# A modulated attention and expert block on eight cores: two weights on another DMA queue, their products moved ahead of the joint q and k weights, fewer dummy products

## The chip, the cores and the metric

One Trainium2 chip, all 8 cores (two dies of four), one launch. Each core works on 256 of the 2048 tokens with all the weights, and nothing passes between cores. The metric is the device time in microseconds (us) of the slowest core.

## The reference, cut to what matters

```python
mod = (silu(c) @ wmod).reshape(2, 6, 1, -1)          # shift, scale and gate, twice
sa, ca, ga, sb, cb, gb = ...                          # one row of 128 each, per batch
ga, gb = sign * max(abs, 0.25)
h = layernorm(x) * (1 + ca) + sa
x = x + ga * attn(h)      # 4 tokens a segment, 8 heads of 16
h = layernorm(x) * (1 + cb) + sb
x = x + gb * ffn(h)       # 8 experts, all computed, weighted by two softmaxes

# attn: q = (h @ proj_qk_w.T + b) @ wq.T + bq, k the same with wk, v with proj_v_w and wv;
# scores masked on the diagonal, softmax, weighted sum of v, out_proj
```

Everything is float32. x is (2, 1024, 128), an expert has weights of 128x512, 128x512 and 512x128.

## The kernel before, in words

Every engine has its own program, written out by hand, in one function `adaln_block`; semaphores order the engines (`x.then_inc(s, 1)`, `wait_ge(s, n)`). An engine runs its program strictly in that order, so an instruction that waits holds all that stands behind it. The 256 tokens of a core are two tiles (t = 0 and 1) of 128.

**First norm and joint weights.** SP issues the transfers: `x`, `attn_qk` (proj_qk_w beside wq and wk, 192 KB), `mod_a` (the columns of wmod for the shift sa and the scale ca, 128 KB). It then waits for `attn_qk_in` and `mod_a_in`, and only after that issues `attn_v`, `late` and the eight experts' weights. VectorE (DVE) sets a tile of zeros, `idle`, and TensorE (PE) multiplies it with itself (`warm(n, bank)`, L444: dummies whose results nobody reads) `WARM["start"]` = 8 times. TensorE then goes on in this order: the product of proj_qk_w with wq and wk, 256 columns (L550); the products of `mod_a` with silu(c), each with that one column repeated 128 times (L555); the transposes of the two normalized tiles `xn` (L561); the bias products (L563); two dummies; the products for q and k (L570, L571). ScalarE (ACT) copies the joint weights to `a_qkv` and forms h of tile 0 (L382); DVE forms `mods` (sa, 1 + ca) and h of tile 1 (L801).

**Attention** follows on TensorE with scores (L587), v (L594), the output weights scaled by the gate, the weighted values (L608) and the projection (L613).

**Second norm.** GpSimd (POOL) computes 1/sqrt(variance) of each tile (L286), DVE subtracts and scales (L833), TensorE transposes (L628), ACT forms h of tile 0 (L413) and DVE h of tile 1 (L838). Around it stand dummies: `WARM["x1"]` = 1, `WARM["x2"]` = 3 ahead of the first transpose, `WARM["h2"]` = 2 between the two.

**Experts.** TensorE then computes gate and up products pair by pair (L459, from expert 3 on in three passes of rounded parts, L464 to L466), the down products three pairs behind, and last the products of L453. ACT, DVE and POOL work beside it. A float32 product is recorded as two pieces, so 8 dummies are 16 pieces.

Of the kernel before, what the change touches and what calls it, by code (L numbers as in the profile page):

```python
# [23 lines left out]
F32 = mybir.dt.float32  # L24
F32R = mybir.dt.float32r
I32 = mybir.dt.int32
ACT = mybir.ActivationFunctionType
# [19 lines left out]
C_COL, QK_B, V_B, IN_BQ, IN_BK, IN_BV, OUT_B = range(7)  # L47
# [11 lines left out]
FIRST_SPLIT = 3  # L59
HI_AT = {0: 2, 1: 4, 2: 7, 3: 10, 4: 12, 5: 13, 6: 14}  # L60

WARM = {"start": 8, "h": 2, "k": 1, "x1": 1, "x2": 3, "h2": 2}

PE_AT = {"cwT": 4, "cwB": 5}

# [6 lines left out]
def adaln_block(nc, xs, mod_a, attn_qk, attn_v, late, experts, out_t):  # L72

    P = 128
    D = mod_a.shape[0]
# [16 lines left out]
    with ExitStack() as ctx:  # L92
        def sb(name, shape, dt=F32):
            return ctx.enter_context(nc.sbuf_tensor(name, shape, dt))

        def ps(name):
            return ctx.enter_context(nc.psum_tensor(name, [P, 512], F32))

        def sem(name):
            return ctx.enter_context(nc.semaphore(name))  # L100
# [6 lines left out]
        mod_a_sb = sb("mod_a_sb", [P, 2 * D])  # L107
# [7 lines left out]
        pick_r = sb("pick_r", [P, E, P], F32R)  # L115
        zero_one = sb("zero_one", [P, 2])
        minus_half = sb("minus_half", [P, TILES])
        idle = sb("idle", [P, P])

        c_exp = sb("c_exp", [P, 1])  # L120
        c_silu = sb("c_silu", [P, 1])
# [6 lines left out]
        a_qkv = sb("a_qkv", [P, 3 * D])  # L128
# [3 lines left out]
        out_b_rep = sb("out_b_rep", [P, P])  # L132
# [17 lines left out]
        x1 = sb("x1", [P, TILES, D])  # L150
# [15 lines left out]
        h2 = sb("h2", [P, N])  # L166
# [13 lines left out]
        u_ps = [ps("u0"), ps("u1")]  # L180
        e_ps = [ps("e0"), ps("e1")]
        m_ps = [ps("m0"), ps("m1")]
        joint_ps, out_w_ps = u_ps[0], u_ps[0]
        mod_a_ps, ga_ps, bias_v_ps, mod_b_ps = g_ps[1], g_ps[1], g_ps[1], u_ps[1]
        xT_ps = (u_ps[1], g_ps[0])
        bias_ps, q_ps, k_ps, score_ps, v_ps = m_ps[0], e_ps[1], e_ps[0], m_ps[1], m_ps[0]
# [6 lines left out]
        x_in, mod_a_in, attn_qk_in, attn_v_in, late_in = sem("x_in"), sem("mod_a_in"), sem("attn_qk_in"), sem("attn_v_in"), sem("late_in")  # L193
        w_in = [sem(f"w_in{e}") for e in range(E)]
        stored = sem("stored")

        idle_set, pool_link, dve_link = sem("idle_set"), sem("pool_link"), sem("dve_link")
        ident_set, head_set, small_set, pick_set = sem("ident_set"), sem("head_set"), sem("small_set"), sem("pick_set")
        c_exp_done, c_link, c_ready, mod_a_up, mod_a_ready, ga_up, ga_raw, mod_b_up, mod_b_raw, gate_ready, gb_ready, cb_ready = (
            sem("c_exp_done"), sem("c_link"), sem("c_ready"), sem("mod_a_up"), sem("mod_a_ready"), sem("ga_up"), sem("ga_raw"),  # L200
            sem("mod_b_up"), sem("mod_b_raw"), sem("gate_ready"), sem("gb_ready"), sem("cb_ready"))
        a_qk_up, a_qk_ready, a_v_up, a_v_ready, bias_up, bias_ready, bias_v_up, b_v_ready, out_w_up, out_w_ready = (
            sem("a_qk_up"), sem("a_qk_ready"), sem("a_v_up"), sem("a_v_ready"), sem("bias_up"), sem("bias_ready"),
            sem("bias_v_up"), sem("b_v_ready"), sem("out_w_up"), sem("out_w_ready"))

        stats_done, moments_done, var_ready, rstd_ready, xn_ready, xT_up, h_by_act, h_by_dve, h_wrapped = (
# [17 lines left out]
        def tile(t):  # L224
            return slice(t * P, (t + 1) * P)

        def col(i):
            return x[:, N + i:N + i + 1]

        def wide(bank, i):  # L230
            return bank[:, i * P:(i + 1) * P]
# [6 lines left out]
        qk_w, in_wT_qk = attn_qk_sb[:, 0:D], attn_qk_sb[:, D:3 * D]  # L238
# [27 lines left out]
        @block.sync  # L266
        def _(sp):
            sp.dma_start(x[:, :], xs).then_inc(x_in, 16)
            sp.dma_start(attn_qk_sb[:, :], attn_qk).then_inc(attn_qk_in, 16)
            sp.dma_start(mod_a_sb[:, :], mod_a).then_inc(mod_a_in, 16)  # L270
            sp.wait_ge(attn_qk_in, 16)
            sp.wait_ge(mod_a_in, 16)
            sp.dma_start(attn_v_sb[:, :], attn_v).then_inc(attn_v_in, 16)
            sp.dma_start(late_sb[:, :], late).then_inc(late_in, 16)
            for e in range(E):
                sp.dma_start(w_raw[:, e, :, :].rearrange("p m f -> p (m f)"), experts[e]).then_inc(w_in[e], 16)
            sp.wait_ge(out_done, 1)
            sp.dma_start(out_t[:, tile(0)], acc[:, tile(0)]).then_inc(stored, 16)
            sp.wait_ge(stored, 32)

        @block.gpsimd
        def _(pool):
# [41 lines left out]
            pool.wait_ge(ga_raw, 1)  # L324
            then(gate(GA))
            pool.wait_ge(ident_set, 1)
            pool.tensor_tensor(out_b_rep[:, :], idle[:, :], col(OUT_B).to_broadcast([P, P]), ALU.add)
            pool.tensor_tensor(ga_diag[:, :], ident[:, :], gates[:, 0:1].to_broadcast([P, D]), ALU.mult).then_inc(gate_ready, 1)
            for t in range(TILES):
                rstd_of(slice(t, t + 1), 2 + t)  # L330
# [20 lines left out]
        def _(act):  # L351
# [20 lines left out]
                act.activation(silu_g[:, p % 2, :], g_ps[p % 2][:, :], ACT.Silu).then_inc(silu_done, 1)  # L372

            act.preload_act_table(ACT.Exp)
            act.wait_ge(x_in, 16)
            act.activation(c_exp[:, :], col(C_COL), ACT.Exp, scale=-1.0).then_inc(c_exp_done, 1)

            act.wait_ge(a_qk_up, 1)
            act.activation(a_qkv[:, 0:2 * D], joint_ps[:, 0:2 * D], ACT.Copy).then_inc(a_qk_ready, 1)
            act.wait_ge(mod_a_ready, 1)  # L380
            act.wait_ge(xT_up, 1)
            act.activation(hT[:, tile(0)], xT_ps[0][:, 0:P], ACT.Identity, scale=mods[:, CA:CA + 1], bias=mods[:, SA:SA + 1]).then_inc(h_by_act, 1)  # L382
# [31 lines left out]
            for p in range(PAIRS):  # L414
# [8 lines left out]
                i = p - PE_AT["cwB"]  # L423
# [16 lines left out]
        @block.tensor  # L440
        def _(pe):
            def warm(n, bank):
                for _ in range(n):
                    pe.matmul(bank[:, 0:P], idle[:, :], idle[:, :], start=True, stop=True)  # L444

            def down_last():

# [95 lines left out]
                                 p % PAIRS_E == 0 and c == 0, p % PAIRS_E == PAIRS_E - 1 and c == 1)  # L543
                last.then_inc(down_up, 1)

            pe.wait_ge(idle_set, 1)
            warm(WARM["start"], m_ps[1])

            pe.wait_ge(attn_qk_in, 16)
            pe.matmul(joint_ps[:, 0:2 * D], qk_w, in_wT_qk, start=True, stop=True).then_inc(a_qk_up, 1)  # L550

            pe.wait_ge(c_ready, 1)
            pe.wait_ge(mod_a_in, 16)
            for i in (SA, CA):
                last = pe.matmul(wide(mod_a_ps, i), mod_a_sb[:, tile(i)], c_silu[:, :].to_broadcast([P, P]), start=True, stop=True)  # L555
            last.then_inc(mod_a_up, 1)

            pe.wait_ge(ident_set, 1)
            for t in range(TILES):
# [2 lines left out]
            for i in range(2):  # L562
                last = pe.matmul(wide(bias_ps, i), in_wT_qk[:, tile(i)], col(QK_B).to_broadcast([P, P]), start=True, stop=True)  # L563
            last.then_inc(bias_up, 1)
            warm(WARM["h"], m_ps[1])

            pe.wait_ge(h_by_act, 1)
            pe.wait_ge(h_by_dve, 1)
            pe.wait_ge(a_qk_ready, 1)
            pe.matmul(q_ps[:, 0:N], a_qkv[:, tile(0)], hT[:, 0:N], start=True, stop=True).then_inc(q_up, 1)  # L570
            pe.matmul(k_ps[:, 0:N], a_qkv[:, tile(1)], hT[:, 0:N], start=True, stop=True).then_inc(k_up, 1)  # L571

            pe.wait_ge(attn_v_in, 16)
# [4 lines left out]

            pe.matmul(joint_ps[:, 2 * D:3 * D], v_w, in_wT_v, start=True, stop=True).then_inc(a_v_up, 1)
            warm(WARM["k"], m_ps[1])  # L580

            pe.wait_ge(head_set, 1)
            for key, needs in ((1, 1), (0, 2), (2, 4)):
                for t in range(TILES):
                    pe.wait_ge(prod_done, needs + int(key == 0 and t == 1))
                    at = (t * KEYS + key_slots[t][key]) * HEADS * SPREAD
                    last = pe.matmul(score_ps[:, at:at + HEADS * SPREAD], prod[:, key, tile(t)], head_of[:, :], start=True, stop=True)  # L587
# [5 lines left out]
            for slot, b in enumerate(v_blocks):  # L593
                last = pe.matmul(wide(v_ps, slot), hT[:, b * STEP:b * STEP + P], a_qkv[:, 2 * D:3 * D], start=True, stop=True)  # L594
# [10 lines left out]
            for t in range(TILES):  # L605
                pe.wait_ge(pv_done, t + 1)
                for slot in range(KEYS):
                    last = pe.matmul(oT_ps[t][:, 0:P], pv[:, t, slot, :], ident[:, :], start=slot == 0, stop=slot == KEYS - 1)  # L608
# [7 lines left out]
            for slot, i in enumerate((GB, SB, CB)):  # L616
                last = pe.matmul(wide(mod_b_ps, slot), late_w[i], c_silu[:, :].to_broadcast([P, P]), start=True, stop=True)
            last.then_inc(mod_b_up, 1)
            warm(WARM["x1"], score_ps)
            pe.wait_ge(x1_ready, TILES)  # L620
            for t in range(TILES):
                last = pe.transpose(x1T_ps[:, tile(t)], x1[:, t, :], ident[:, :])
            last.then_inc(x1T_up, 1)
            warm(WARM["x2"], score_ps)

            for t in range(TILES):
                pe.wait_ge(x2_ready, t + 1)
                pe.transpose(x2T_ps[t][:, 0:P], xn[:, t, :], ident[:, :]).then_inc(x2T_up, 1)  # L628
                if t == 0:
                    warm(WARM["h2"], u_ps[0])  # L630
            for p in range(IN_PARTS + LAG):
# [7 lines left out]
                i = p - PE_AT["cwB"]  # L639
                if 0 <= i < E // 2:  # L640
# [5 lines left out]
                    for c in range(2):  # L646
                        last = pe.matmul(m_ps[(i + 1) % 2][:, c * N:(c + 1) * N], pick_r[:, 2 * i + c, :], cwT[:, :], start=True, stop=True)
# [5 lines left out]
                if p == PE_AT["cwT"]:  # L653
                    pe.wait_ge(cw_ready, 1)
                    for t in range(TILES):
                        last = pe.transpose(m_ps[0][0:2 * E, tile(t)], cw_parts[:, t, :].bitcast(F32), ident[:, :])
# [4 lines left out]
        def _(dve):  # L661
# [112 lines left out]
                    dve.scalar_tensor_tensor(out=acc[:, tile(t)], in0=last_ps[t], scalar=gates[:, GB:GB + 1], in1=acc[:, tile(t)],  # L774
                                             op0=ALU.mult, op1=ALU.add).then_inc(out_done, 1)

            dve.memset(idle[:, :], 0.0).then_inc(idle_set, 1)  # L777
            dve.memset(cwT[:, :].bitcast(F32), 0.0).then_inc(cwT_cleared, 1)

            dve.wait_ge(x_in, 16)  # L780
# [15 lines left out]
            dve.wait_ge(mod_a_up, 1)  # L796
            dve.wait_ge(small_set, 1)
            dve.tensor_tensor(mods[:, :], mod_a_ps[:, 0:2 * P:P], zero_one[:, :], ALU.add).then_inc(mod_a_ready, 1)
            dve.wait_ge(mod_a_ready, 1)
            dve.wait_ge(xT_up, 2)  # L800
            dve.tensor_scalar(hT[:, tile(1)], xT_ps[1][:, 0:P], mods[:, CA:CA + 1], mods[:, SA:SA + 1], ALU.mult, ALU.add).then_inc(h_by_dve, 1)  # L801
# [101 lines left out]
```

## Time and profile before

| | us |
|---|---|
| median of 3 runs | 61.79 |
| lowest and highest | 61.42, 62.05 |
| the profiled execution, slowest core with what lies around its span | 62.07 |
| its span on the slowest core (core 1) | 60.4 |
| spans of the eight cores | 59.5 to 60.4 |
| TensorE busy with products, share of the span | 93% |
| VectorE, ScalarE, GpSimd busy | 56%, 52%, 54% |

The span is from a core's first to its last instruction; the device time is 1.67 us longer (62.07 less 60.4). Times of rows are us from the span's start, on core 1 unless another is named. In the chain of waits each row is a stretch in which the named work held up the end; in the order of time a row is one or more instructions, and the end of a TensorE row is modelled.

### The profile page before, as it was taken

How to read it: one execution, taken by the hardware profiler on the slowest of the kernel's cores; microseconds unless marked ns; L12 is line 12 of the kernel's file. 1: busy time of each engine (PE TensorE's matmuls, PEld its weight loads, DVE VectorE, ACT ScalarE, POOL GpSimd, SP SyncE). 2: the span in 40 equal slices, each digit the busy share in tenths (PEclk: the TensorE clock that was granted, in tenths of full speed). 3: DMA queues.
4: the chain of work that ended last, by engine and by line, in shares of the span. 5: the costliest groups of instructions: out<-in, count | busy, mean ns of one | idle time of the engine just before them, and what ended most of it. 6: DMA issues, size and time to landing. Idle time of an engine off the chain costs nothing.

```text
span 60.4 us, 1143 instructions; the slowest of 8 cores (59.5 to 60.4 us)
## 1 busy us (share of the span) xinstructions
PE 56.2 (93%) x390; PEld 53.0 (88%) x390; DVE 33.5 (56%) x95; ACT 31.6 (52%) x63; POOL 32.5 (54%) x52
## 2 busy tenths in 40 slices
PE   2999999989998999999999999999999999999930
PEld 2997999979797988888889999999999999999910
DVE  2054319292864089987034529646868759754720
ACT  4401533193233389998299797674646744621000
POOL 4964914700193000005999999999999990431000
PEclk9999999999999999999999999999999999999999
DMA  0761768999999999997200000000000000000011
GB/s 0 187 84 35 220 122 200 297 350 309 289 366 324 326 326 301 350 343 277 94 0 0 11 5 0 0 0 0 0 5 0 0 0 0 11 0 0 0 43 43
DMA packets 2166, 7.43 MB, mean 123 GB/s; under 512 B 240, under 2 KB 1008, under 8 KB 2160
## 3 DMA queue, kind: packets, MB, share of 16 engines
q1 hardware_dynamic: 2016, 7.29, 39.4%
q10 hardware_dynamic: 144, 0.07, 0.4%
q8 instruction: 3, 0.05, 0.3%
q14 instruction: 3, 0.02, 0.2%
HBM read 7.22 MB, written 0.13 MB: 122 GB/s over the span
## 4 chain that ended last, share of the span: by engine, by line
PE 88%; DVE 4%; issue 1%; ACT 1%; ACTq 0%; DVEq 0%
PE g L459 9%; PE m L444 9%; PE u L459 9%; PE e L459 9%; PE g L466 4%; PE u L466 4%; PE u L465 4%; PE g L465 4%; PE u L464 4%; PE g L464 4%; PE e L466 3%; PE e L465 3%; PE e L464 3%; PE m L453 3%; PE g L608 3%; PE m L587 3%
## 5 line engine op out<-in xcount | busy, mean ns | idle before, releaser
L253 POOL TENSOR_TENSOR w_lo<-w_raw,w_hi 128x512 fp32r<-128x512 f32 x14 | 17.6, 1285 | 9.0 <-DVE h_lo L859 9.0
L372 ACT ACTIVATE silu_g<-g 128x512 f32<-128x512 f32 x16 | 9.5, 592 | 4.8 <-PE g L466 2.5
L359 ACT ACTIVATE w_hi<-w_raw 128x512 fp32r<-128x512 f32 x14 | 8.3, 621 | 0.7 <-DMA w_raw<-experts 0.5
L752 DVE TENSOR_TENSOR act_f<-silu_g,u 128x512 f32<-128x512 f32 x8 | 5.5, 686 | 4.7 <-issue 2.8
L757 DVE TENSOR_TENSOR act_lo<-u,act_hi 128x512 fp32r<-128x512 f32 x8 | 5.5, 692 | 4.3 <-ACT act_hi L366 4.3
L444 PE MATMUL m<-idle 128*128 128x128 f32 x30 | 6.0, 358 | 1.1 <-DVE idle L777 1.1
L366 ACT ACTIVATE act_hi<-u 128x512 fp32r<-128x512 f32 x8 | 4.8, 598 | 3.9 <-DVE u L752 3.9
L459 PE MATMUL g<-h,w_raw 128*128 128x256 f32 (+1 forms) x28 | 6.5, 355 | 0.2 <-ACT h L413 0.2
L752 DVE TENSOR_TENSOR u<-silu_g,u 128x512 f32<-128x512 f32 x8 | 5.6, 696 | 1.8 <-PE u L466 1.5
L459 PE MATMUL u<-h,w_raw 128*128 128x256 f32 (+1 forms) x28 | 6.4, 349 | 0.0
L444 PEld LDWEIGHTS m<-idle 128*128 128x128 f32 x30 | 5.4, 265 | 1.1 <-DVE idle L777 1.1
L464 PE MATMUL g<-h_hi,w_lo 128*128 128x256 f32 x20 | 6.3, 317 | 0.0
L262 POOL TENSOR_TENSOR acc<-acc,part 128x256 f32<-128x256 f32 x6 | 4.4, 739 | 3.5 <-DVE part L766 3.4
L459 PE MATMUL e<-act_f,w_raw 128*128 128x256 f32 x24 | 6.2, 378 | 0.0
L466 PE MATMUL g<-h_lo,w_hi 128*128 128x256 f32 x20 | 5.6, 280 | 0.0
L465 PE MATMUL g<-h_hi,w_hi 128*128 128x256 f32 x20 | 5.6, 279 | 0.0
L459 PEld LDWEIGHTS g<-h,w_raw 128*128 128x128 f32 x28 | 4.7, 190 | 0.8 <-issue 0.4
L459 PEld LDWEIGHTS u<-h,w_raw 128*128 128x128 f32 x28 | 4.9, 191 | 0.5
L459 PEld LDWEIGHTS e<-act_f,w_raw 128*128 128x128 f32 x24 | 4.3, 190 | 0.4
L286 POOL TENSOR_TENSOR rstd<-var_eps,minus_half 128x1 f32<-128x1 f32 (+1 forms) x3 | 1.8, 616 | 5.1 <-DVE var_eps L681 5.0
L466 PE MATMUL e<-act_lo,w_hi 128*128 128x256 f32 x16 | 4.5, 280 | 0.0
L466 PE MATMUL u<-h_lo,w_hi 128*128 128x256 f32 x16 | 4.5, 279 | 0.0
(163 smaller groups left out, 128.3 us busy)
## 6 DMA issues: line engine op xcount, KB each, us to landing
w_raw<-experts SPq DMA_DIRECT2D x8, 768.0 KB, 14.6
late_sb<-late SPq DMA_DIRECT2D x1, 264.0 KB, 2.8
attn_qk_sb<-attn_qk SPq DMA_DIRECT2D x1, 192.0 KB, 2.5
attn_v_sb<-attn_v SPq DMA_DIRECT2D x1, 192.0 KB, 2.5
x<-xs SPq DMA_DIRECT2D x1, 132.0 KB, 2.1
mod_a_sb<-mod_a SPq DMA_DIRECT2D x1, 128.0 KB, 3.6
out_t<-acc SPq DMA_DIRECT2D x1, 64.0 KB, 1.6
out_t<-acc ACTq DMA_DIRECT2D x1, 64.0 KB, 1.7
```

The costliest lines, as they stand in the source:

```text
L253: eng.tensor_tensor(w_lo[:, e - FIRST_SPLIT, m, :], w_raw[:, e, m, :], w_hi[:, e - FIRST_SPLIT, m, :].bitcast(F32), ALU.subtract).then_inc ...
L262: return eng.tensor_tensor(acc[:, :], acc[:, :], part[:, e % 2, :], ALU.add)
L359: act.activation(w_hi[:, e - FIRST_SPLIT, m, :], w_raw[:, e, m, :], ACT.Copy).then_inc(w_hi_done, 1)
L366: act.activation(act_hi[:, p % RING, :], u_ps[p % 2][:, :], ACT.Copy).then_inc(hi_done, 1)
L372: act.activation(silu_g[:, p % 2, :], g_ps[p % 2][:, :], ACT.Silu).then_inc(silu_done, 1)
L444: pe.matmul(bank[:, 0:P], idle[:, :], idle[:, :], start=True, stop=True)
L459: return pe.matmul(out, w_raw[:, e, m, tile(chunk)], moving, start=first, stop=end)
L464: pe.matmul(out, w_lo[:, e - FIRST_SPLIT, m, tile(chunk)], hi, start=first, stop=False)
L465: pe.matmul(out, w_hi[:, e - FIRST_SPLIT, m, tile(chunk)], hi, start=False, stop=False)
L466: return pe.matmul(out, w_hi[:, e - FIRST_SPLIT, m, tile(chunk)], lo, start=False, stop=end)
L752: dve.tensor_tensor(out, silu_g[:, p % 2, :], u_ps[p % 2][:, :], ALU.mult).then_inc(act_done, 1)
L757: dve.tensor_tensor(act_lo[:, p % RING, :], u_ps[p % 2][:, :], act_hi[:, p % RING, :].bitcast(F32), ALU.subtract).then_inc(lo_done, 1)
```

## The change: what it does

- `mod_a` is issued by ACT on its own queue, behind its table load and a wait for `small_set` (a semaphore that POOL raises after its two one-column memsets L309 and L310), instead of third on SP's queue. SP's wait for both transfers stays.
- The products with `mod_a` come ahead of the joint weights, and take 4 columns each instead of 128.
- The joint product is two products, q's into the bank u0 and k's into e0. ACT copies q's half, and DVE copies k's half between `mods` and its half of h. Each of the two later products waits for its own half.
- The dummies at the start are 7 instead of 8, after the transpose of x1 (`x2`) 1 instead of 3, between the second norm's transposes (`h2`) 1 instead of 2.
- The dummies multiply a constant zero column, read 128 times, instead of the tile `idle`. DVE's memset of `idle` and TensorE's wait for it are gone; POOL's addition of `out_b` reads the same constant.

```diff
-WARM = {"start": 8, "h": 2, "k": 1, "x1": 1, "x2": 3, "h2": 2}
+WARM = {"start": 7, "h": 2, "k": 1, "x1": 1, "x2": 1, "h2": 1}
...
-        joint_ps, out_w_ps = u_ps[0], u_ps[0]
+        joint_ps, joint_k_ps, out_w_ps = u_ps[0], e_ps[0], u_ps[0]
...
             sp.dma_start(attn_qk_sb[:, :], attn_qk).then_inc(attn_qk_in, 16)
-            sp.dma_start(mod_a_sb[:, :], mod_a).then_inc(mod_a_in, 16)
             sp.wait_ge(attn_qk_in, 16)
...
-            pool.tensor_tensor(out_b_rep[:, :], idle[:, :], col(OUT_B).to_broadcast([P, P]), ALU.add)
+            pool.tensor_tensor(out_b_rep[:, :], nc.const_aps.tensor(0.0, [P, P], F32), col(OUT_B).to_broadcast([P, P]), ALU.add)
...
             act.preload_act_table(ACT.Exp)
+            act.wait_ge(small_set, 1)
+            act.dma_start(mod_a_sb[:, :], mod_a).then_inc(mod_a_in, 16)
             act.wait_ge(x_in, 16)
...
-            act.wait_ge(a_qk_up, 1)
-            act.activation(a_qkv[:, 0:2 * D], joint_ps[:, 0:2 * D], ACT.Copy).then_inc(a_qk_ready, 1)
+            act.wait_ge(a_q_up, 1)
+            act.activation(a_qkv[:, 0:D], joint_ps[:, 0:D], ACT.Copy).then_inc(a_q_ready, 1)
...
             def warm(n, bank):
+                zeros = nc.const_aps.tensor(0.0, [P, P], F32)
                 for _ in range(n):
-                    pe.matmul(bank[:, 0:P], idle[:, :], idle[:, :], start=True, stop=True)
+                    pe.matmul(bank[:, 0:P], zeros, zeros, start=True, stop=True)
...
-            pe.wait_ge(idle_set, 1)
             warm(WARM["start"], m_ps[1])
...
-                last = pe.matmul(wide(mod_a_ps, i), mod_a_sb[:, tile(i)], c_silu[:, :].to_broadcast([P, P]), start=True, stop=True)
+                last = pe.matmul(mod_a_ps[:, i * P:i * P + 4], mod_a_sb[:, tile(i)], c_silu[:, :].to_broadcast([P, 4]), start=True, stop=True)
...
-            pe.wait_ge(a_qk_ready, 1)
+            pe.wait_ge(a_q_ready, 1)
             pe.matmul(q_ps[:, 0:N], a_qkv[:, tile(0)], hT[:, 0:N], start=True, stop=True).then_inc(q_up, 1)
+            pe.wait_ge(a_k_ready, 1)
...
-            dve.memset(idle[:, :], 0.0).then_inc(idle_set, 1)
...
+            dve.wait_ge(a_k_up, 1)
+            dve.tensor_copy(a_qkv[:, D:2 * D], joint_k_ps[:, 0:D]).then_inc(a_k_ready, 1)
             dve.wait_ge(mod_a_ready, 1)
```

TensorE from its start to the q product, before (a name is the first letter of a PSUM bank, `<-` what is read, then partitions and columns):

```order
1 L444 MATMUL m<-idle 128x128 x8
2 L550 MATMUL u<-attn_qk_sb 128x256
3 L555 MATMUL g<-c_silu,mod_a_sb 128x128 x2
4 L561 MATMUL u<-ident,xn 128x128
5 L561 MATMUL g<-ident,xn 128x128
6 L563 MATMUL m<-x,attn_qk_sb 128x128 x2
7 L444 MATMUL m<-idle 128x128 x2
8 L570 MATMUL e<-hT,a_qkv 128x256
```

The same place now:

```order
1 L445 MATMUL m<-const-float32-0.0 128x128 x7
2 L552 MATMUL g<-c_silu,mod_a_sb 128x4 x2
3 L556 MATMUL u<-attn_qk_sb 128x128
4 L557 MATMUL e<-attn_qk_sb 128x128
5 L562 MATMUL u<-ident,xn 128x128
6 L562 MATMUL g<-ident,xn 128x128
7 L564 MATMUL m<-x,attn_qk_sb 128x128 x2
8 L445 MATMUL m<-const-float32-0.0 128x128 x2
9 L571 MATMUL e<-hT,a_qkv 128x256
```

The joint weights moved behind the products with `mod_a`, in two halves, and nothing else changed its place.

DVE around h of tile 1 in the first norm, now:

```order
8 L796 TENSOR_SCALAR xn<-x,moments,rstd 128x128 x2
9 L799 TENSOR_TENSOR mods<-g,zero_one 128x2
10 L801 COPY a_qkv<-e 128x128
11 L804 TENSOR_SCALAR hT<-g,mods 128x128
12 L807 TENSOR_TENSOR b_qk<-m,x 128x2
```

The copy (L801) is new; the rows around it stood one behind the other before.

TensorE from the transpose of x1 to the first expert products, now:

```order
26 L624 MATMUL e<-ident,x 128x128 x2
27 L445 MATMUL m<-const-float32-0.0 128x128
28 L630 MATMUL m<-ident,xn 128x128
29 L445 MATMUL u<-const-float32-0.0 128x128
30 L630 MATMUL g<-ident,xn 128x128
31 L460 MATMUL g<-h,w_raw 128x128 x2
```

Row 27 was three dummies and row 29 two.

## Rows read from the trace of the kernel before

**Rows 1.** Spans and mean granted clock, cores 1 and 7.

```profile
core 1: 60.4 us, clock 1.000
...
core 7: 59.5 us, clock 1.000
```

**Rows 2.** Chain of waits, core 1, front: start us, us, what.

```profile
1.11 3.78 PE m L444 x16
4.89 0.85 PE u L550 x2
5.74 0.85 PE g L555 x4
6.59 0.21 PE u L561
...
7.02 0.59 PE m L563 x4
7.61 0.45 PE m L444 x4
```

**Rows 3.** TensorE of core 7 in order of time: start us, us.

```profile
5.53 0.66 PE L555 MATMUL g<-c_silu,mod_a_sb 128*128 128x128 f32 x4
...
7.14 0.60 PE L570 MATMUL e<-hT,a_qkv 128*128 128x256 f32 x2
```

**Rows 4.** TensorE of core 3 in order of time.

```profile
5.27 0.70 PE L550 MATMUL u<-attn_qk_sb 128*128 128x256 f32 x2 [0.58 <-DMA attn_qk_sb<-attn_qk]
```

**Rows 5.** Issues on SP's queue, core 1: start us, us of issuing.

```profile
1.69 0.42 SPq L270 DMA_DIRECT2D mod_a_sb<-mod_a  x1
5.33 0.33 SPq L273 DMA_DIRECT2D attn_v_sb<-attn_v  x1
```

**Rows 6.** DMA issues of core 1: KB each, median us to landing.

```profile
attn_qk_sb<-attn_qk SPq DMA_DIRECT2D x1, 192.0 KB, 2.5
...
x<-xs SPq DMA_DIRECT2D x1, 132.0 KB, 2.1
mod_a_sb<-mod_a SPq DMA_DIRECT2D x1, 128.0 KB, 3.6
```

**Rows 7.** Core 1 by windows: engines, PEclk, DMA share, GB/s.

```profile
3.00:4.00 1.00, 1.00 (x6) 1.00 (x6) 0.88 (x8) 0.12 (x1) 0.41 (x2) 1.00 1.03 131
4.00:5.00 1.00, 1.00 (x6) 1.00 (x5) 0.26 (x1) 0.00 (x0) 0.71 (x1) 1.00 0.17 57
```

**Rows 8.** All engines of core 1 in order of time, first microseconds.

```profile
0.79 1.28 ACT L374 ACT_TABLE_LOAD   x1 [0.79 <-PEq L896]
...
0.89 0.17 DVE L777 MEMSET idle<- 128x128 f32 x1 [0.89 <-PEq L896]
...
1.54 0.10 POOL L310 MEMSET zero_one<- 128x1 f32 x1
...
4.74 0.60 DVE L795 TENSOR_SCALAR xn<-x,moments,rstd 128x128 f32<-128x128 f32 x2 [0.86 <-POOL rstd L286]
...
7.89 0.60 PE L570 MATMUL e<-hT,a_qkv 128*128 128x256 f32 x2
```

**Rows 9.** The same, core 1, second norm.

```profile
17.07 0.35 DVE L833 TENSOR_SCALAR xn<-x,moments,rstd 128x128 f32<-128x128 f32 x1 [0.15 <-POOL rstd L286]
...
17.83 0.27 PE L628 MATMUL m<-ident,xn 128*128 128x128 f32 x1
...
18.22 0.46 ACT L413 ACTIVATE h<-m,raw_mods,cb_one 128x128 f32<-128x128 f32 x1 [1.01 <-PE m L628]
...
18.38 0.27 PE L628 MATMUL g<-ident,xn 128*128 128x128 f32 x1
...
18.80 0.41 DVE L838 TENSOR_SCALAR h<-g,cb_one,raw_mods 128x128 f32<-128x128 f32 x1 [0.79 <-PE g L628]
18.82 0.68 PE L459 MATMUL g<-h,w_raw 128*128 128x128 f32 x4 [0.17 <-ACT h L413]
```

**Rows 10.** The same, core 1, products with 16 columns.

```profile
20.84 0.35 PE m L505 x4
```

More of the change, by code:

```diff
@@ L117, in adaln_block @@
         minus_half = sb("minus_half", [P, TILES])
-        idle = sb("idle", [P, P])
         c_exp = sb("c_exp", [P, 1])
@@ L195, in adaln_block @@
         stored = sem("stored")
-        idle_set, pool_link, dve_link = sem("idle_set"), sem("pool_link"), sem("dve_link")
+        pool_link, dve_link = sem("pool_link"), sem("dve_link")
         ident_set, head_set, small_set, pick_set = sem("ident_set"), sem("head_set"), sem("small_set"), sem("pick_set")
@@ L201, in adaln_block @@
             sem("mod_b_up"), sem("mod_b_raw"), sem("gate_ready"), sem("gb_ready"), sem("cb_ready"))
-        a_qk_up, a_qk_ready, a_v_up, a_v_ready, bias_up, bias_ready, bias_v_up, b_v_ready, out_w_up, out_w_ready = (
-            sem("a_qk_up"), sem("a_qk_ready"), sem("a_v_up"), sem("a_v_ready"), sem("bias_up"), sem("bias_ready"),
+        a_q_up, a_k_up, a_q_ready, a_k_ready, a_v_up, a_v_ready, bias_up, bias_ready, bias_v_up, b_v_ready, out_w_up, out_w_ready = (
+            sem("a_q_up"), sem("a_k_up"), sem("a_q_ready"), sem("a_k_ready"), sem("a_v_up"), sem("a_v_ready"), sem("bias_up"), sem("bias_ready"),
             sem("bias_v_up"), sem("b_v_ready"), sem("out_w_up"), sem("out_w_ready"))
@@ L544, in down_split @@
                 last.then_inc(down_up, 1)
-            pe.wait_ge(idle_set, 1)
             warm(WARM["start"], m_ps[1])
-            pe.wait_ge(attn_qk_in, 16)
-            pe.matmul(joint_ps[:, 0:2 * D], qk_w, in_wT_qk, start=True, stop=True).then_inc(a_qk_up, 1)
             pe.wait_ge(c_ready, 1)
@@ L554, in _ @@
             for i in (SA, CA):
-                last = pe.matmul(wide(mod_a_ps, i), mod_a_sb[:, tile(i)], c_silu[:, :].to_broadcast([P, P]), start=True, stop=True)
+                last = pe.matmul(mod_a_ps[:, i * P:i * P + 4], mod_a_sb[:, tile(i)], c_silu[:, :].to_broadcast([P, 4]), start=True, stop=True)
             last.then_inc(mod_a_up, 1)
+            pe.wait_ge(attn_qk_in, 16)
+            pe.matmul(joint_ps[:, 0:D], qk_w, in_wT_qk[:, 0:D], start=True, stop=True).then_inc(a_q_up, 1)
+            pe.matmul(joint_k_ps[:, 0:D], qk_w, in_wT_qk[:, D:2 * D], start=True, stop=True).then_inc(a_k_up, 1)
             pe.wait_ge(ident_set, 1)
```

## The prediction

> **What bounds the kernel now.** I read the spans of the cores first, then the chain of waits on the slowest, then both norms in order of time. The profiled execution took 62.07 us, its span 60.4, so 1.67 lies around the span. TensorE is busy for 93% of the span, and from the first expert products at 18.82 [rows 9] it has nearly no gap to the end. So what can be won lies ahead of that, and everything won there should reach the end. A comparison of cores supports this. Core 7 starts its q product at 7.14 and core 1 at 7.89 [rows 3, 8], 0.75 later, and the spans differ by 0.9 [rows 1]. A delay at the q product comes out at the end at least in full.
>
> Now the front on core 1, in the chain [rows 2]. It is TensorE alone, row behind row from 1.11 to the q product at 7.61 + 0.45 = 8.06 (this view places work 0.17 later than the view in order of time, 7.89 [rows 8]; I stay with the chain's times). The reader is to look at what one piece costs. Four pieces of the `mod_a` products take 0.85, which is 0.213 each. Four dummies at 7.61 take 0.45, 0.113 each, for the same 128 columns. The pieces of the beginning run at half the pace of the later ones: 1.2 GHz, then 2.4. The column of the granted clock reads 1.00 all along [rows 1, 7], so the durations decide. When does the pace change? The four bias pieces take 0.59: with n at the lower pace, 0.213n + 0.111(4 - n) = 0.59 gives n = 1.4, so at 7.02 + 1.4 x 0.213 = 7.3. On core 7 the four `mod_a` pieces, which begin at 5.53, are already shorter: from 5.53 to the next product is 0.50, since the row of 0.66 ends with a tail of some 0.16. The same sum gives n = 0.5 and a change near 5.6, or 5.8 in the chain's times [rows 3]. The cores change pace at different moments, and those that change late end last: 1.5 us later costs 0.75 at q and 0.9 at the end, 0.5 to 0.6 us for each us.
>
> That gives a handy rule for a late core. If A is when q would start with every piece slow and S when the pace changes, q starts at (A + S)/2, as what is left after S runs twice as fast. Before: A = 4.89 + 0.85 + 0.85 + 0.42 (two transposes) + 0.85 + 0.85 = 8.71, S = 7.33, so 8.02, where the trace has 8.06. **Of every microsecond taken out of the front a late core gets only half**, unless S moves too.
>
> **The change, the front.** The end of the start dummies: without the wait for `idle` TensorE starts with the others, between 0.79 and 0.89 [rows 8] instead of 1.11, so 0.22 to 0.32 earlier, taken as 0.25; one dummy less is 2 x 0.213 = 0.43. They end at 4.89 - 0.68 = 4.21. Next come the `mod_a` products, which need the transfer. Before it was issued at 1.69 and landed 3.6 later, at 5.3, where SP's next issue stands at 5.33 [rows 5, 6]. Now ACT issues it behind `zero_one`, set at 1.54 + 0.10 [rows 8], so at about 1.7 if the issue does not wait for the table load, and at 2.07 if it does (0.79 + 1.28 [rows 8]). How long it flies no row shows for this place. The nearest rows: `x`, first on its queue and as large (132 KB), took 2.1; `attn_qk`, behind `x`, 2.5; `mod_a` third on that queue 3.6 [rows 6]. The 16 engines are full from 3 to 4 at only 131 GB/s, and at 0.17 from 4 to 5 [rows 7], so what competes is over soon after 4. That bounds the landing: 1.7 + 2.1 = 3.8 and 1.7 + 3.6 = 5.3. I take the middle, 4.5. A TensorE that comes out of a wait loses some pipeline: the first 16 dummies took 3.78 for 16 x 0.213 = 3.41, so 0.37, and I use landing + 0.4 = 4.9 (not earlier than 4.21).
>
> The price of the four pieces with 4 columns is unknown at the slow pace. At the fast one, pieces of 16 columns take 0.35 / 4 = 0.09 [rows 10], which is what the weight load costs. So 0.35 for four if that doesn't depend on the pace, 0.7 if it doubles; I take 0.6. Joint product in two halves: 0.85 as before. Then 0.42, 0.85 and 0.85 unchanged. A = 4.9 + 0.6 + 0.85 + 0.42 + 0.85 + 0.85 = 8.47. If S stays at 7.33, q starts at 7.90; if S comes 0.25 earlier with TensorE's start, at 7.78. That is 0.12 to 0.24 earlier by the rule's own 8.02, so **0.2 us in the front**. With a landing at 3.8 the wait is gone: A = 7.78, q at 7.43 to 7.56, a gain of 0.46 to 0.59. With 5.3, A = 9.27, q at 8.18 to 8.30, a loss of 0.16 to 0.28.
>
> Others in the front. DVE's new copy has 128 columns of PSUM; h of tile 0 from PSUM costs ACT 0.46, h of tile 1 0.41 [rows 9], so 0.3 to 0.4. Behind it DVE queues h of tile 1, for which q waits. It is covered: k's half is up two transposes (0.42) before the second tile, and after that stand four bias pieces and four dummies on TensorE (0.9 to 1.7), more than the 0.5 that h needs. If `attn_qk` landed late the joint product and all behind it would wait: core 3 had it land at 5.2, and TensorE stood idle for 0.58 [rows 4]. Then core 3 gains only the time of the `mod_a` pieces that now come before. The transposes can't come before `xn`, 4.74 + 0.60 = 5.34 [rows 8]; by my sum they come at 6.35, so nothing is lost there. SP issues `attn_v`, `late` and the experts as much earlier as the transfer lands, which nobody waits for afterwards. Memset, `out_b` and the split of the copies: nothing, each lies beside TensorE.
>
> What if a second queue is no second path? The row shows only that the third transfer of one queue took 1.1 us longer than the second [rows 6]. The Trainium skill, DMA: Bandwidth & Descriptors, section Issuing engines are not separate DMA queues, says that transfers from all issuing engines run on the same 16 engines and interleave, and that a second issuer saves only the time of issuing. By that rule the landing stays at 5.3, the front loses 0.2, and the total below is 61.7 instead of 61.3; the full engines between 3 and 4 [rows 7] speak for it, the nearly empty ones after 4 against.
>
> **The change, second norm.** `xn` of tile 0 is ready at 17.07 + 0.35 = 17.42, yet its transpose is at 17.83 [rows 9]: six pieces of dummies (from 17.16, 0.11 each) stand before it. With one dummy (two pieces, done about 17.4) it starts at about 17.5. Out of a wait a first piece takes 0.07 more (0.68 against 0.61 for four), so ACT's h of tile 0, on which the experts' first product waits, comes 0.33 - 0.07 = 0.26 earlier: 0.25. Bounds: 0.15 if the weight load wakes up slowly, 0.33 without a loss. The second transpose (18.38) moves too, and DVE's h of tile 1 (18.80 + 0.41) is needed only after eight pieces of tile 0, 0.9 behind 18.82. The removed dummies cost something only if the pace falls.
>
> Sum: 0.2 + 0.25 = 0.45 us off. From the profiled 62.07 that is 61.6; the profiled execution lies 0.28 above the median of the runs shown, so against 61.79 it is **61.3**. With the bounds 60.9 (0.59 + 0.33 off) to 61.9 (0.28 lost, 0.15 won).
>
> **The rivals.** *Late landing*: above, 61.7; for it the shared engines, against it the short flight of `x`. *Early landing*: near 4.0, 61.0; for it `x` with 2.1, against it the traffic of `attn_qk` at the same moment. *The pace changes later* (the other side). The change takes work off TensorE early on: it idles from 4.21 to the landing, and pieces of 4 columns stream next to nothing. If on one core of eight the pace therefore rises later, that core sets the time, at 0.5 to 0.6 us for each us. At a delay of 0.8 us (0.45 / 0.55) the gain is gone; with 2.5 us it is 0.9 slower, 62.7. For it: the gap is new on every core. Against it: core 3 idled 0.58 before its joint product and changed pace soon after, as its two pieces of 256 columns took 0.70 in all [rows 4]. The Trainium skill, TensorE: Matmul & The Clock Gate, section The HAM clock gate, says that 1.2 GHz is the default and sustained activity releases it; here the dummies come before the change of pace on all cores looked at, which agrees. *The pace falls in the second norm*: the same from the other end, with the dense expert products at half pace, 1 us and more; no row shows a fall, even in the waits of attention.
>
> **How the numbers follow.** Forecast 0.48; late landing 0.14; early landing 0.2; later pace 0.14; fall in the second norm 0.04. About 1% (0.6 us) is what a measurement of this kernel can tell from no change. Faster by more: the early landing and a third of the forecast, 0.35. Slower by more: most of the last two, 0.16. Within 1%: 0.49. The range takes in the early landing with its best bounds and most of the later pace: 60.7 to 62.5.
>
> **What would show it.** In the profile after: the issue on ACT's queue at 1.7 and `mod_a` landing at 4.3 to 4.7; first dummy at 0.85; an idle stretch before the `mod_a` pieces; these at 0.1 to 0.18 each; q in the chain near 7.8 on the slowest core; ACT's h in the second norm 0.55 after `xn` of tile 0 is done instead of 0.80, and no slow pieces after. Wrong it would be by a landing after 5, by a pace change after 7.5 on any core, or if the fast cores gain and the slowest doesn't.

## The result: 3.3% slower, because about half the cores change pace some three microseconds later

| | median us | runs | ratio to before, 95% interval |
|---|---|---|---|
| before | 61.79 | 61.42 to 62.05 | |
| changed | 64.09 | 63.54 to 64.41 | 1.0334, 1.0275 to 1.0394 |

The forecast was 61.3, in a range of 60.7 to 62.5. The profiled execution took 63.54 us, with a span of 61.8. A core that changes pace late also appears now and then in the kernel before, and since the ratios leave out the runs that stand out as slow among those of the same kernel, I count beside them the cores with a span of 61.3 us or more, over all runs: 17 of 32 in the changed kernel (5, 1, 5 and 6 in its four runs).

The spans of the changed kernel's cores:

```profile
core 0: 61.6 us, clock 0.999
core 1: 61.8 us, clock 0.998
core 2: 61.4 us, clock 1.000
core 3: 61.6 us, clock 1.000
core 4: 59.1 us, clock 0.998
core 5: 59.6 us, clock 1.000
core 6: 61.7 us, clock 0.997
core 7: 61.0 us, clock 0.972
```

Before they lay between 59.5 and 60.4 [rows 1]. Now there are two kinds: cores 4 and 5 are better than most of the old ones, five are over 61.3, and core 7 is in between. The chain of waits on core 1 (start us, us, what) answers to [rows 2]:

```profile
0.79 0.88 ACT L372
1.67 3.55 DMA mod_a_sb<-mod_a
5.22 0.14 issue
5.35 0.99 PE g L552 x4
6.34 0.63 PE u L556 x2
6.97 0.43 PE e L557 x2
7.40 0.21 PE u L562
7.61 0.21 PE g L562
7.83 0.85 PE m L564 x4
8.68 0.85 PE m L445 x4
9.53 0.85 PE e L571 x2
10.39 0.49 PE e L573 x2
```

The chain no longer begins with dummies but with the transfer of `mod_a`, which lands at 5.22, where it landed at 5.3 before [rows 5, 6]. And the pieces of 128 columns still take 0.85 / 4 = 0.213 at 8.68; before, the same dummies took 0.113 [rows 2]. Only the k product (0.49 for two pieces of 256 columns, where the q product took 0.85) shows the change of pace, near 10.5 in the chain's times instead of 7.3. The q product starts at 9.53 in the chain instead of 8.06. My own rule (A + S)/2 splits the 1.5 us: all pieces slow gives A = 9.53; with the old S = 7.33 q would start at 8.43. So 0.4 us come from TensorE's later work and 1.1 us from the late change of pace.

TensorE of cores 1 and 4 in order of time (start us, us; in brackets idle time and what ended it):

```profile
0.83 3.33 PE L445 MATMUL m<-const-float32-0.0 128*128 128x128 f32 x14 [0.83 <-PEq L899]
5.35 0.99 PE L552 MATMUL g<-c_silu,mod_a_sb 128*128 128x4 f32 x4 [1.20 <-DMA mod_a_sb<-mod_a]
...
9.33 1.06 PE L571 MATMUL e<-hT,a_qkv 128*128 128x256 f32 x2
```

```profile
5.04 0.58 PE L552 MATMUL g<-c_silu,mod_a_sb 128*128 128x4 f32 x4 [0.88 <-DMA mod_a_sb<-mod_a]
5.47 0.47 PE L556 MATMUL u<-attn_qk_sb 128*128 128x128 f32 x2
...
7.12 0.60 PE L571 MATMUL e<-hT,a_qkv 128*128 128x256 f32 x2
```

Both run out of work near 4.2 and wait about a microsecond. Core 4 comes out of the wait at full pace (0.43 from 5.04 to 5.47 for four pieces, against 0.85 on core 1). Its row of dummies is as long as core 1's (3.33), so its change fell in the wait. Core 1 comes out at half pace and keeps it for five more microseconds. Core 7 shows the third case. Its dummies are shorter, so it had changed before its wait of 1.43, and it comes out at full pace at 5.4:

```profile
0.83 3.16 PE L445 MATMUL m<-const-float32-0.0 128*128 128x128 f32 x14 [0.83 <-PEq L899]
5.42 0.58 PE L552 MATMUL g<-c_silu,mod_a_sb 128*128 128x4 f32 x4 [1.43 <-DMA mod_a_sb<-mod_a]
```

Then it falls. By windows of core 7 (TensorE, weight load, DVE, ACT, POOL, then the granted clock as a share of full speed, DMA share, GB/s):

```profile
6.00:7.00 1.00, 1.00 (x10) 1.00 (x11) 0.57 (x3) 0.52 (x2) 0.86 (x2) 1.00 0.55 113
7.00:8.00 1.00, 1.00 (x7) 1.00 (x7) 0.41 (x2) 0.52 (x2) 0.82 (x1) 0.55 1.08 345
8.00:9.00 1.00, 1.00 (x4) 0.82 (x3) 0.00 (x0) 0.00 (x0) 0.00 (x0) 0.50 0.34 33
9.00:10.00 1.00, 1.00 (x5) 0.82 (x5) 0.10 (x1) 0.47 (x1) 0.00 (x0) 0.50 0.83 123
10.00:11.00 1.00, 1.00 (x9) 1.00 (x8) 1.00 (x4) 0.28 (x2) 0.03 (x1) 0.74 0.58 209
```

Here the record itself shows the level of 1.2 GHz (0.50) from 7.1 to 10.5, though TensorE is busy all the time in it.

The second norm of core 1 answers to [rows 9]:

```profile
18.97 0.35 DVE L836 TENSOR_SCALAR xn<-x,moments,rstd 128x128 f32<-128x128 f32 x1 [0.15 <-POOL rstd L284]
...
19.37 0.33 PE L630 MATMUL m<-ident,xn 128*128 128x128 f32 x1
...
19.82 0.46 ACT L413 ACTIVATE h<-m,raw_mods,cb_one 128x128 f32<-128x128 f32 x1 [0.72 <-PE m L630]
```

From the end of `xn` (19.32) to ScalarE's h it is 0.50 us, before 0.80. That gain, 0.3 us, is there on every core, and the pace holds behind it.

### The profile page after: what moved, and what is told of

Same layout as the page of the kernel before. It is cut to its first block, busy times and chain, and to the rows that moved or that the text cites. A ratio compares the mean times of both kernels' runs of the same rounds, so it can differ in the third digit from the quotient of the medians.

```text
span 61.8 us, 1131 instructions; the slowest of 8 cores (59.1 to 61.8 us)
## 1 busy us (share of the span) xinstructions
PE 56.9 (92%) x384; PEld 53.5 (87%) x384; DVE 33.6 (54%) x95; ACT 31.2 (51%) x63; POOL 32.5 (53%) x52
## 4 chain that ended last, share of the span: by engine, by line
PE 82%; DMA 6%; DVE 4%; ACT 3%; issue 1%; ACTq 0%; DVEq 0%
PE g L460 9%; PE u L460 8%; PE e L460 8%; DMA mod_a_sb<-mod_a 6%; PE g L467 4%; PE u L467 4%; PE u L466 4%; PE g L466 4%; PE g L465 4%; PE u L465 4%; PE e L467 3%; PE e L466 3%; PE e L465 3%; PE m L454 3%; PE g L610 3%; PE m L445 2%
## 5 line engine op out<-in xcount | busy, mean ns | idle before, releaser
L445 PE MATMUL m<-const-float32-0.0 128*128 128x128 f32 x24 | 5.5, 390 | 0.8 <-PEq L899 0.8
L445 PEld LDWEIGHTS m<-const-float32-0.0 128*128 128x128 f32 x24 | 4.9, 296 | 0.8 <-issue 0.8
```

Source lines behind the costliest of these rows:

```text
L445: pe.matmul(bank[:, 0:P], zeros, zeros, start=True, stop=True)
```

## The experiments

Three sets of four kernels, each set with its own runs of the kernel before (medians 62.30, 62.74 and 61.97). "Cores" below are those with a span of 61.3 or more, a count that misses a few late ones; the kernel before has 4 of 104 in the first set, 10 of 200 in the second (in 9 of 25 runs), 0 of 280 in the third. In the profiles every such core had its change of pace after 8.5. Of the cores between 60.8 and 61.2 three were of that kind, one was core 7 above, five waited for `attn_v`, and on two (core 0 in runs 6 and 7) the chain of waits passes through the transfer of the experts' weights, which SP issues behind the landing of `mod_a`.

**1. Fewer dummies in the second norm, alone.**

```diff
-WARM = {"start": 8, "h": 2, "k": 1, "x1": 1, "x2": 3, "h2": 2}
+WARM = {"start": 8, "h": 2, "k": 1, "x1": 1, "x2": 1, "h2": 1}
```

> The kernel before with one part of the change alone: one dummy instead of three after the transpose of x1, one instead of two between the transposes of the second norm. Theory (TensorE's late change of pace, caused by idle time ahead of the mod_a products, makes the whole loss; the second norm wins its 0.25 us): 61.5, 0.25 below the kernel before, and in the trace ScalarE's h of the second norm starts 0.55 us after xn of tile 0 is done instead of 0.80. Rival (the loss is in the second norm, where the fewer dummies let the pace fall): 62.5 or more, with 128-column pieces of 0.213 us after it.

Ratio 1.003 (0.9988 to 1.0072), 7 of 80 cores. The loss of the change isn't here. The trace has the gain: on core 0 `xn` ends at 17.54, h starts at 18.05, 0.51.

```profile
17.19 0.35 DVE L833 TENSOR_SCALAR xn<-x,moments,rstd 128x128 f32<-128x128 f32 x1 [0.15 <-POOL rstd L286]
...
18.05 0.46 ACT L413 ACTIVATE h<-m,raw_mods,cb_one 128x128 f32<-128x128 f32 x1 [0.72 <-PE m L628]
```

But the time didn't fall, so my 61.5 was a miss. In the profiled execution the slowest core (core 2, 61.0) lost more elsewhere:

```profile
9.93 0.49 PE L575 MATMUL g<-c_silu,attn_v_sb 128*128 128x128 f32 x2 [1.23 <-DMA attn_v_sb<-attn_v]
```

**2. The joint product first again**, the rest as changed (the two `matmul` lines moved ahead of `wait_ge(c_ready, 1)`).

> The changed kernel with the two halves of the joint product put back ahead of the mod_a products, all else as changed. Theory (idle time): the halves fill 0.85 us of the 0.9 to 1.4 us in which TensorE waited for mod_a, so every core changes pace by 7.5 again and the time is 61.3 to 61.7. Rival (zero columns read 128 times, or four columns, or the second queue keep the pace down): stays at 63.5 or more.

Ratio 1.0164 (1.0118 to 1.0209), 63.34 us, 9 of 32 cores. Half of the loss is gone, not all: filling the wait helps, but cores 0, 2, 4 and 7 still wait 0.6 to 0.8 us for `mod_a`, go on with the four-column pieces, and change late. The other four wait as long, 0.7 to 1.1, but they had changed pace before the wait, kept it, and end at 58.9 to 59.4. Core 6 of them:

```profile
3.93 0.39 PE L550 MATMUL u<-attn_qk_sb 128*128 128x128 f32 x2
...
5.64 0.58 PE L556 MATMUL g<-c_silu,mod_a_sb 128*128 128x4 f32 x4 [1.10 <-DMA mod_a_sb<-mod_a]
```

So the wait alone doesn't tell whether a core is late; it matters on the cores that haven't changed pace when it begins.

**3. Ten dummies at the start**, the rest as changed.

```diff
-WARM = {"start": 7, "h": 2, "k": 1, "x1": 1, "x2": 1, "h2": 1}
+WARM = {"start": 10, "h": 2, "k": 1, "x1": 1, "x2": 1, "h2": 1}
```

> The changed kernel with 10 dummies at the start instead of 7: they end 1.28 us later, near 5.5, when mod_a lands. Theory (idle time): no core changes pace after 7.5; the q product comes at (5.5 + 0.85 + 0.85 + 0.42 + 0.85 + 0.85 + 7.2)/2 = 8.3, 0.2 to 0.3 later than before, less 0.25 in the second norm: 61.6 to 62.0. Rival (the late landing as such, with 2.9 us of TensorE's work queued behind it): no better than 64. Rival (products of zero constants don't count as work): no better than 64 either.

Ratio 1.0226 (1.0167 to 1.0286), 63.77 us, 11 of 32 cores. My theory of idle time alone fell here. Core 1 had hardly any idle time and still kept half pace to 9.7:

```profile
0.83 4.61 PE L445 MATMUL m<-const-float32-0.0 128*128 128x128 f32 x20 [0.83 <-PEq L899]
5.55 0.99 PE L552 MATMUL g<-c_silu,mod_a_sb 128*128 128x4 f32 x4
6.39 0.77 PE L556 MATMUL u<-attn_qk_sb 128*128 128x128 f32 x2
...
9.52 0.73 PE L571 MATMUL e<-hT,a_qkv 128*128 128x256 f32 x2
```

**4. The kernel before with 5 dummies at the start**, nothing else (`"start": 8` to `5`).

> The kernel before with 5 dummies at the start instead of 8 and nothing else: its queue order, products and tile of zeros stay. They end at 3.6, and TensorE then idles for some 0.8 us in all before the mod_a products. Theory (idle time alone does it): some cores change pace only after 9, at least one in most runs, and the time is 62.8 to 64. Rival (order, constants or queue do it): mod_a lands at the same time, so 61.6 to 61.9.

Ratio 1.025 (1.0216 to 1.0283), 63.82 us, 21 of 32 cores. Fewer dummies and the idle time behind them, with the old order, queue, columns and tile of zeros, do nearly the harm of the whole change (1.0334). Core 1 waited 0.77 for `mod_a` and then:

```profile
5.75 1.19 PE L555 MATMUL g<-c_silu,mod_a_sb 128*128 128x128 f32 x4 [0.77 <-DMA mod_a_sb<-mod_a]
...
8.86 1.06 PE L570 MATMUL e<-hT,a_qkv 128*128 128x256 f32 x2
```

**5. The kernel before with 4 columns in the `mod_a` products**, nothing else (`[P, P]` to `[P, 4]`).

> The kernel before with one edit: the mod_a products take 4 columns instead of 128. Theory A (idle time is the only cause): the four pieces keep their place and nothing idles, so the pace changes by 7.5 on every core, and the time stays within 0.1 us of the kernel before. Theory B (pieces with 4 columns count against the change of pace as idle time does): some cores keep 0.213 us per piece until 9 or later, and the time is 1.0 to 1.8 us above the kernel before.

Ratio 0.9987 (0.9895 to 1.0078), but over all runs the median is 63.46 beside 62.74, with 11 of 80 cores in 7 of 10 runs, beside 10 of 200 in 9 of 25. The ratio rests on the three runs of ten that have no such core, so it can't show this harm. The count leans towards it, and no core of the profile was late: inconclusive by itself.

**6. Both repairs**: 10 dummies and 128 columns, the rest as changed.

```diff
-                last = pe.matmul(mod_a_ps[:, i * P:i * P + 4], mod_a_sb[:, tile(i)], c_silu[:, :].to_broadcast([P, 4]), start=True, stop=True)
+                last = pe.matmul(wide(mod_a_ps, i), mod_a_sb[:, tile(i)], c_silu[:, :].to_broadcast([P, P]), start=True, stop=True)
```

> The changed kernel with both repairs: 10 dummies at the start, and 128 columns again in the mod_a products. Theory B: TensorE is busy with full pieces until mod_a lands, every core changes pace by 7.5, q comes 0.2 later than before and the second norm gives 0.3 back: within 0.3 us of the kernel before. Theory C (zeros read from one constant column 128 times, or the order, keep the pace down): 1 us or more above the kernel before, as with 10 dummies and 4 columns.

Ratio 0.9983 (0.9935 to 1.0031), 62.25 us, 2 of 80 cores, both in one run. Together with run 3 (11 of 32), from which it differs in the columns alone, it shows that the four columns count. Cores 0 and 4 waited longer for `mod_a` than core 1 of run 3. Core 0 is at full pace behind the wait; core 4 comes out at half pace, as core 1 of run 3 did, and yet changes near 6.9:

```profile
5.82 0.68 PE L552 MATMUL g<-c_silu,mod_a_sb 128*128 128x128 f32 x4 [0.47 <-DMA mod_a_sb<-mod_a]
6.34 0.39 PE L556 MATMUL u<-attn_qk_sb 128*128 128x128 f32 x2
```

```profile
5.87 1.19 PE L552 MATMUL g<-c_silu,mod_a_sb 128*128 128x128 f32 x4 [0.43 <-DMA mod_a_sb<-mod_a]
6.86 0.43 PE L556 MATMUL u<-attn_qk_sb 128*128 128x128 f32 x2
```

The changed kernel with 7 dummies and 128 columns was not run, so how its loss divides between the idle time and the thin pieces isn't shown. The order, ACT's queue, the split in two banks, DVE's copy and the constant zeros are all in this kernel, and cost nothing that the second norm doesn't pay back.

**7. The kernel before with the constant zeros** (no tile `idle`, no wait for it), 8 dummies.

> The kernel before with the dummies on the constant zeros and no tile of zeros to set; all else as before. Theory B: the dummies start 0.28 earlier and end 0.28 earlier, the joint product follows at once on cores where attn_qk is there, 0.1 to 0.2 faster or the same. Theory C (constant zeros don't bring the change of pace): 1 us or more slower.

Ratio 1.0168 (1.0078 to 1.0258), 63.42 us, 4 of 32 cores, one in each run. I had expected a small gain. The ratio overstates the loss, as the runs with such a core stay in it on this side and none does on the other; over all runs it is 63.42 beside 62.74. In the profile it is core 1. `attn_qk` landed after the end of the dummies on cores 4 and 6 too, but of the three only core 1 had not changed pace by then:

```profile
0.83 3.75 PE L445 MATMUL m<-const-float32-0.0 128*128 128x128 f32 x16 [0.83 <-PEq L895]
5.14 1.22 PE L550 MATMUL u<-attn_qk_sb 128*128 128x256 f32 x2 [0.56 <-DMA attn_qk_sb<-attn_qk]
```

Over all profiles of kernels with 128 columns, seven cores idled 0.2 to 0.5 us ahead of their change of pace, and changed by 7.4; nine (this one and the eight of run 4) idled 0.56 to 2.0 us ahead of it, and changed at 8.9 or later.

**8. The kernel before with `mod_a` on ACT's queue**, nothing else.

> The kernel before with mod_a issued on ScalarE's queue behind the wait for the small constants, all else as before. Both queues share the engines: mod_a lands between 5.0 and 5.5 as in the changed kernel, x and attn_qk up to 0.5 later than before, and the time is the same within 0.3 us. If a second queue were a path of its own, mod_a would land near 4 and the time would not fall either, since TensorE's own work fills the front.

Ratio 0.9939 (0.988 to 0.9998), 1 of 80 cores. The queue by itself is no loss, perhaps a small gain.

**9. Constant zeros and 9 dummies.**

> The kernel before with the dummies on the constant zeros, as in the run with the constants alone, but 9 of them, so that they end at 5.04 instead of 4.61 (the kernel before: 4.89). Theory (what hurt in the run with the constants alone was that TensorE ran out of work 0.28 us earlier on cores where attn_qk lands late): a core with a span of 61.3 or more becomes rarer, at most 3 of 32 and not in every run, and the time is within 0.3 us of the kernel before. Rival (products of a column read 128 times don't count as work): again a core of 61.3 or more in every run, 1.0 us slower.

Ratio 0.9984 (0.9941 to 1.0026), 0 of 80 cores. The constant zeros bring the change of pace. But in this set the kernel before had no such core either, so whether run 7 lost by its dummies' earlier end stays likely and not shown.

**10 to 12. Candidates.** All keep the joint product first and 128 columns, put `mod_a` on ACT's queue and take the fewer dummies of the second norm: with constant zeros and 9 dummies (10), with the tile and 8 (11), with the tile, 9, and SP's `wait_ge(mod_a_in, 16)` taken out, so that `attn_v` goes earlier (12).

> A candidate for the best version: the kernel before with the constant zeros and 9 dummies at the start, mod_a on ScalarE's queue, one dummy each at the two places of the second norm; the joint product first and 128 columns as before. Theory: the second norm's 0.3 us with no idle time added in the front, 0.2 us faster in the median (ratio 0.994 to 1.0). Rival: the fewer dummies of the second norm only show idle time that another wait had, no difference.

> The kernel before with two parts of the change alone: mod_a on ScalarE's queue and the fewer dummies of the second norm. 8 dummies on the tile of zeros, order and columns as before. Theory: 0.3 us faster, ratio 0.993 to 0.998. Rival (attn_v, which lands last on the slowest cores, sets the time there): the spread of the cores grows and the time stays.

> The kernel before with 9 dummies on the tile of zeros, mod_a on ScalarE's queue, fewer dummies in the second norm, and SP issues attn_v, late and the experts as soon as attn_qk has landed, without waiting for mod_a. Theory: attn_v lands up to 1 us earlier, so no core waits for it before the gate product (0.5 to 1.2 us on the slowest cores in several profiles), and the time is 0.4 us below the kernel before. Rival: the experts' transfers now compete with mod_a, which lands 0.3 or more later and costs what was won.

Ratios 0.9952 (0.9924 to 0.998), 0.9935 (0.9905 to 0.9964) and 0.9959 (0.9934 to 0.9984); medians 61.69, 61.71 and 61.75 beside 61.97; 0 of 96, 2 of 96 and 0 of 96 cores. All three beat the kernel before by 0.4 to 0.7% (the changed kernel was not run in this set), and they can't be told apart. ScalarE's h follows `xn` after 0.5 us in all of them, but since run 1 gave 1.003 and run 8 0.9939, how much of the gain is the second norm's and how much the queue's isn't shown. In the profile of 12 no core waited for `attn_v` ahead of the gate product, in that of 11 cores 0 and 1 did, for 0.67 and 0.52; the expected further 0.1 us doesn't show, perhaps because 12's ninth dummy costs its slow cores about as much; that was not tested.

## Why the prediction was wrong

**What bounds the kernel: right.** The front passes to the end. Core 1's q product started 1.47 later. That product and k's, now mostly at half pace, cost 0.5 more, so that `xn` of the second norm is 1.90 later (18.97 for 17.07). The second norm gave 0.30 back, and the span grew by 1.4.

**The landing: wrong.** I took 4.5, the middle of 3.8 and 5.3, from the short flight of `x`. `mod_a` landed at 5.22 on core 1 (1.67 + 3.55), and SP's issue behind it stood between 4.98 and 5.45 on the eight cores. ACT did not hold the issue for its table load (1.67, inside the load), and that bought nothing. The engines were full from 3 to 4 [rows 7], and that row should have weighed more than the flight of `x`. An early landing does occur: in the profiles of all kernels `mod_a` landed at 4.0 to 4.3 on 6 of 112 cores, twice from SP's queue and four times from ACT's, so it isn't the queue that brings it. The Trainium skill's sentence in DMA: Bandwidth & Descriptors, section Issuing engines are not separate DMA queues, that all issuers share the 16 engines, agrees with this landing; I gave that rival 0.14.

**Four columns: mis-sized.** I took 0.6 for four pieces, between 0.35 and 0.7. They cost 0.85 at half pace (5.35 to the next product at 6.20) and 0.43 at full pace (core 4), just as much as 128 columns. Two other terms were off and nearly cancel: coming out of the wait cost 0.27 instead of 0.4 (5.22 to 6.34, less 0.85), and the two joint halves 1.06 instead of 0.85 (6.34 to 7.40 in the chain). The row of 16 columns [rows 10] held at neither pace.

**The pace: the step that failed.** The sum kept S at 7.33 or 0.25 earlier, and A, not S, was to carry the change. S went to 10.5 on core 1, worth 1.1 us at q, and four other cores of the profile changed as late (9.4 or after). I had the mechanism as a rival, with the gap and the thin pieces as its cause, at 0.14 and 62.7 us; it was the outcome, and larger. What misled me was the argument against it, that core 3 before had idled 0.58 us and changed soon after [rows 4]. It had changed before. Its row of dummies, just above the one I read, is shorter than on core 1 (3.58 us against 3.78):

```profile
1.11 3.58 PE L444 MATMUL m<-idle 128*128 128x128 f32 x16 [1.11 <-DVE idle L777]
```

So that core proved nothing about idle time ahead of the change. I also read the eight cores as a spread with a tail, when the changed kernel has two groups with a gap of 2 us between them: on a core that misses its change, it comes not the length of the wait later but some three microseconds (10.5 for 7.3 on core 1). And with eight cores, of which the last sets the time, a chance of one in two per core is a loss in every run.

**The second norm: right**, 0.30 for 0.25, but run 1 didn't get faster by it, and in its profile the slowest core waited for `attn_v` instead.

The Trainium skill, TensorE: Matmul & The Clock Gate, section The HAM clock gate, says that sustained activity releases the lower clock. Runs 3, 4 and 6 agree (11 of 32, 21 of 32 and 2 of 80 cores); I had cited it for the rival and then let one core outweigh it.

## What to carry to other kernels

Dummies ahead of the first real products are there for the clock, not to pass the time: before taking one out, or letting a transfer's landing come next in TensorE's order, see on every core whether its pace has changed by then, since one core that misses it costs more than all the front can win. Put work that has its data (here the joint product) between the dummies and the late transfer, and let the dummies last until the landing. A wait that only a few cores show is evidence about those cores' state at that moment; read the rows just before it too.

## What the runs showed of the hardware that I had not expected

- The pace can fall again in busy time: core 7 of the changed kernel had full pace at 5.4, after a wait of 1.43, stood at a granted 0.50 from 7.1 to 10.5, and rose again.
- The granted clock reads 1.00 in the first microseconds although pieces of 128 columns take 0.213 us; on core 7 only the fall after that is recorded. For the start, durations are to be read.
- A float32 piece costs the same with 4 columns as with 128: 0.213 and 0.11 us at the two paces.
- A DMA issued on ACT's queue during its table load is not held by it (issued at 1.67, load from 0.79 to 2.07).
